# Splitting ScalarE's penalty by PSUM bank, with a wait of its own for each score product

**Profile.** The page is one execution under the profiler, slowest core; times in us unless marked ns, Lnnn a source line. Parts: engine busy times, 40 slices in busy tenths (PEclk is TensorE's granted clock), DMA queues, the critical chain, the costliest instruction groups (busy, mean ns, idle before and its releaser), DMA issues. The chain is left out here.

```text
span 1382.3 us, 35432 instructions
## 1 busy us (share of the span) xinstructions
PE 1150.8 (83%) x13621; PEld 903.0 (65%) x13621; DVE 1152.6 (83%) x2007; ACT 996.9 (72%) x1675; POOL 243.3 (18%) x623
## 2 busy tenths in 40 slices
PE   6965588889988898889888898888988988888885
PEld 4644367666776677667766677667766776666664
DVE  1123689999999999999999999999999999998883
ACT  1234388778877788778877787778877887877654
POOL 0001301221113110221022211311122201321001
PEclk9978799999999999999999999999999999999997
DMA  2100100010101000010001010101001010100000
GB/s 76 38 0 1 52 19 19 17 47 19 30 19 49 18 26 20 27 45 24 21 14 53 19 30 18 39 25 30 19 24 46 12 31 18 53 19 27 15 17 12
DMA packets 36766, 37.56 MB, mean 27 GB/s; under 512 B 5049, under 2 KB 36473, under 8 KB 36601
## 3 DMA queue, kind: packets, MB, share of 16 engines
q1 hardware_dynamic: 36600, 35.31, 8.3%
HBM read 22.80 MB, written 12.49 MB: 26 GB/s over the span
## 5 line engine op out<-in xcount | busy, mean ns | idle before, releaser
L592 PE MATMUL pair<-stack 98*128 98x128 bf16 (+1 forms) x3072 | 474.6, 247 | 152.2 <-ACT pen L910 104.3
L901 ACT ACTIVATE wT<-pair 128x768 f32<-128x768 f32 x384 | 311.4, 811 | 222.4 <-PE pair L592 220.9
L592 PEld LDWEIGHTS pair<-stack 98*128 98x128 bf16 (+1 forms) x3072 | 270.5, 98 | 281.7 <-ACT pen L910 121.6
L1049 DVE MAX8 top_a<-pair 128x8 f32<-128x746 f32 x384 | 342.3, 932 | 91.7 <-PE pair L592 90.2
L1054 DVE MATCH_REPLACE8 rest<-top_a,pair 128x746 f32<-128x746 f32 x384 | 351.7, 923 | 0.0
L592 PE MATMUL pair<-neg_big,pen 128*128 128x128 bf16 x2304 | 349.1, 220 | 0.0
L910 ACT ACTIVATE pen<-pair,top_b 128x746 bf16<-128x746 f32 x384 | 329.0, 882 | 20.2 <-DVE top_b L1060 1.2
L1060 DVE MAX8 top_b<-rest 128x8 f32<-128x746 f32 x384 | 338.7, 923 | 0.0
L592 PEld LDWEIGHTS pair<-neg_big,pen 128*128 128x128 bf16 x2304 | 226.3, 98 | 31.7 <-issue 2.3
L565 POOL CAST shift<-top_a 128x2 bf16<-128x2 f32 x192 | 37.0, 193 | 896.3 <-DVE top_a L1049 594.1
L592 PE MATMUL pair<-W_cols,wo_cols 128*128 128x128 f32 x1320 | 183.8, 285 | 0.0
(11 more groups left out here) (116 smaller groups left out, 1103.7 us busy)
## 6 DMA issues: line engine op xcount, KB each, us to landing
qk_parts<-parts SPq DMA_DIRECT2D x48, 192.0 KB, 1.9
stack<-qk_parts SPq DMA_DIRECT2D x128, 72.0 KB
stack<-qk_parts SPq DMA_DIRECT2D x128, 48.0 KB
stack<-qk_parts SPq DMA_DIRECT2D x128, 24.0 KB
x_sb<-in_x_dram SPq DMA_DIRECT2D x8, 375.0 KB
out_dram<-res SPq DMA_DIRECT2D x8, 320.0 KB
out_dram<-res SPq DMA_DIRECT2D x8, 53.0 KB
W_rows<-in_L_tok_W_dram SPq DMA_DIRECT2D x1, 320.0 KB, 3.2
```

The lines of the kernel that those rows point to most:

```text
L592: return nc.tensor.matmul(o, lhsT=l, rhs=r, start=start, stop=stop, skip_group_check=True)
L901: nc.scalar.activation(wT[:, (i // GROUP) % 2, :, i % GROUP, :].rearrange("p (f k) q -> p f k q", f=2), pair[2][:, :, 0:3 * P].rearrange(" ...
L1049: apart(nc.vector.max(top_a[:, s, :], pair[s][:, :, 0:H2])).then_inc(s_ta, 1)
```

**Old kernel.**

- median of 3 runs: 1385.78 us (1385.48 to 1385.96)
- profiled execution, its own time: 1384.05 us
- its span: 1382.3 us
- VectorE busy: 1152.6 us (83%), 2007 instructions
- TensorE busy (products): 1150.8 us (83%), 13621 instructions
- ScalarE busy: 996.9 us (72%), 1675 instructions
- GpSimd busy: 243.3 us (18%), 623 instructions
- penalty (L910): 384 operations, 329.0 us
- granted TensorE clock, mean: 0.977 of full speed

**Reference program.**

```python
N, M, DIM, HEADS, TOPK = (4, 512, 128, 8, 16)
...
qkv = x @ qkv_w.T + qkv_b
q, k, v = jnp.split(qkv, [c, 2 * c], axis=-1)
...
logits = jnp.einsum('bmd,bpd->bmp', qd * scale, kd)
_, idx = lax.top_k(logits, TOPK)
gather = jax.vmap(lambda t, i: t[i])
k_sel = gather(k, idx)
v_sel = gather(v, idx)
attn = jax.nn.softmax(jnp.einsum('bmd,bmkd->bmk', q * scale, k_sel), axis=-1)
out = jnp.einsum('bmk,bmkd->bmd', attn, v_sel)
```

**Patch.** The penalty of a tile becomes two ScalarE operations, one for each bank (373 columns each), and each adds one to `s_pen`, so every wait on this semaphore counts twice as far. Each of the two score products of a tile waits on its own: the first for the half of the first bank, the second for the half of the second. All other waits on the penalty stay at the end of a whole tile.

```diff
--- before.py
+++ after.py
@@ -724,9 +724,10 @@
                 if isinstance(b, int) and b == 0 and i == 0:
                     pe.wait_ge(s_ones, 2)
                     pe.wait_ge(s_drain, NF)
-                if not (isinstance(b, int) and b == 0 and i < 2):
-                    pe.wait_ge(s_pen, n - 1)
                 for f in range(2):
+                    if not (isinstance(b, int) and b == 0 and i < 2):
+
+                        pe.wait_ge(s_pen, 2 * n - 3 + f)
                     last = mm(pair[s][:, f, 0:H2], stack[0:RQ, u, 0, P * (i % NT):P * (i % NT + 1)],
                               stack[0:RQ, u, 1, H2 * f:H2 * (f + 1)])
                 last.then_inc(s_sc, 1)
@@ -761,7 +762,7 @@
                 before, m = steps(b, j, 2)
                 if before is not None:
                     pe.wait_ge(s_rowc, b * (TPB // 2) + before // 2 + 1)
-                    pe.wait_ge(s_pen, m + 1)
+                    pe.wait_ge(s_pen, 2 * (m + 1))
                     if not (isinstance(b, int) and b == 0 and before < 2):
                         pe.wait_ge(s_wT, m)
                     masked_half(before, 0)
@@ -774,7 +775,7 @@
 
                 if before is not None:
                     warm(b, j, WARM_MID, ALONE_MID)
-                    pe.wait_ge(s_pen, m + 2)
+                    pe.wait_ge(s_pen, 2 * (m + 2))
                     pe.wait_ge(s_wT, m + 1)
                     masked_half(before + 1, 0)
                 if i is not None:
@@ -907,8 +908,9 @@
                 act.wait_ge(s_tb, n + 1)
                 if not (isinstance(b, int) and b == 0 and i < 2):
                     act.wait_ge(s_st, n - 1)
-                nc.scalar.activation(halves(pen[:, s, 0:N]), pair[s][:, :, 0:H2], ACT.Relu,
-                                     bias=top_b[:, s, 7:8], scale=-1.0).then_inc(s_pen, 1)
+                for f in range(2):
+                    nc.scalar.activation(pen[:, s, H2 * f:H2 * (f + 1)], pair[s][:, f, 0:H2], ACT.Relu,
+                                         bias=top_b[:, s, 7:8], scale=-1.0).then_inc(s_pen, 1)
 
             def normalise(p, fb):
                 if p == HB_AT:
@@ -1056,7 +1058,7 @@
                     for s in range(2):
                         dve.wait_ge(s_rest, n + s + 1)
                         if started:
-                            dve.wait_ge(s_pen, n + s - 1)
+                            dve.wait_ge(s_pen, 2 * (n + s - 1))
                         apart(nc.vector.max(top_b[:, s, :], rest[:, s, :])).then_inc(s_tb, 1)
                 if begun(b) and j == 54:
 
```

**After the run.** About level: a run takes 0.13% more time than it did.

The changed kernel takes 1387.10 us (median of 20 runs, 1386.10 to 1388.91) against 1385.59 us (20 runs) for the kernel before: ratio 1.0013, 95% interval 1.0007 to 1.0019. The forecast was 1424 us, 38 us slower; what was measured is under 2 us.

A forecast was written before the change was run, and what follows sets the result against it. The prediction had VectorE nearly full, waiting at each pair's turn on ScalarE's penalty; 192 pairs x 0.2 us = 38 us more (12 if VectorE's cycle alone counts, 54 if ScalarE's) gave 1424 us, between 1401 and 1441.

The forecast's parts named there:

- The path: Head stage, turn of the pair: VectorE waits for the scores, which wait for ScalarE's penalty of the tile before.
- The gain of one product: Score products: the first moves under the second half of the penalty, only the other stays behind it; 0.16 us gained.
- the length of a half: Penalty on ScalarE: one half takes 573 ns, as an operation with a bias over 373 columns; two take 1146.
- the overlap of operations on ScalarE: Penalty on ScalarE: operations back to back overlap by 0.04 us, so two halves take 1.09 for 0.86, 0.22 more each tile.
- the prediction's rival: Penalty on ScalarE: second half's fixed part hides behind the first; each pair gains 0.16 us, about 1356 us; chance of faster 0.06.
- 0.06 later: Even tile's scores, on VectorE's cycle: they come 0.06 us later; 12 us over 192 pairs where that cycle alone counts.
- The odd tile's delay: Odd tile's scores: 2 x 0.22 - 0.16 = 0.28 us later, delaying the masked half and hence the exponential.
- The slack: Products after the exponential end about as GpSimd's shift arrives: roughly 0.1 us swallowed, 0.2 reaches the next penalty through ScalarE.

**Why the prediction was wrong.**

The main cause of the outcome: splitting the penalty costs the even tile (the first of each pair) 0.15 us, and the separate waits give back 0.16, one score product. With the split kept and the separate waits taken away the kernel took 1413.81 us, 28.3 us more than before (ratio 1.0206, 1.0184 to 1.0228); with both it takes 1387.10 (1.0013). Cost and gain are each about 2% and cancel.

The prediction followed the right path and set the wrong sizes.

- **The path was right.** It said that VectorE waits at the turn of each pair for the scores, which wait for the penalty. The kernel with the split penalty and without the separate waits shows it: VectorE waits 119.9 us for scores in place of 90.2, and the time is 28.3 us more.
- **The gain of one product, 0.16 us, was right** (VectorE's pass begins 1.63 us after the penalty with the separate waits, 1.79 without them), and so was the length of a half, 573 ns, taken from another operation with a bias over 373 columns.
- **The step that failed is the overlap of operations on ScalarE.** The prediction took it to be 0.04 us, because two whole penalties of 0.88 ended within 1.72, and so put a pair of halves at 1.09 us (2 x 0.573 - 0.04 is 1.11), 0.22 us more for every tile. But there the second penalty wasn't following close behind the first: it was waiting for VectorE. In the kernel before, VectorE's two last passes run from 712.15 to 713.92, and the second penalty starts at 713.95, 0.84 us after the first (713.11):

```profile
712.15 1.77 DVE L1060 MAX8 top_b<-rest 128x8 f32<-128x746 f32 x2
```

```profile
713.95 0.88 ACT L910 ACTIVATE pen<-pair,top_b 128x746 bf16<-128x746 f32 x1
```

Where VectorE was ahead, two penalties of the same kernel took 1.66 us, an overlap of 2 x 0.882 - 1.66 = 0.10:

```profile
650.28 1.76 DVE L1060 MAX8 top_b<-rest 128x8 f32<-128x746 f32 x2
```

```profile
651.42 0.38 ACT L959 ACTIVATE stack<-pair 2x256 bf16<-2x256 f32 x1
651.82 1.66 ACT L910 ACTIVATE pen<-pair,top_b 128x746 bf16<-128x746 f32 x2
```

Four halves in 1.96 us give nearly the same, (4 x 0.573 - 1.96) / 3 = 0.11. The second half therefore starts 0.46 us after the first, a tile ends at about 1.03 us in place of 0.88, and the cost is 0.15 us, not 0.22. It is not nothing either, as the prediction's rival had it, in which the whole fixed part hides (1356 us). That VectorE's pass begins at 1.63 us (1.64 before), and not 0.06 later, is this term. The Trainium skill's page "ScalarE: Activation LUTs", in "What ACT_TABLE_LOAD costs", states that back-to-back operations overlap by about 93 ns, and that a bias by pointer adds about as much. The trace comes close to both: 0.10 to 0.11 us of overlap, and 573 ns with a bias against 480 without one (the copies into `att_sc`) over the same 373 columns. From that page's formula (280 ns + 0.833 per column) an estimate of the cost of a split tile is 280 - 93 = 187 ns; the 0.15 us measured decides.
- **The odd tile's delay was put at 0.28 us and is about 0.08**: the exponential comes 2.73 us after the start of the penalty in place of 2.65. The same misread wait counts twice here: two splits cost 0.30 us, but 0.06 of that fell into the time in which ScalarE had waited for VectorE (the second penalty starts 0.84 us after the first there, 0.78 where it need not wait), so the penalties end 0.24 us later (1.96 against 1.72), and the product gives back 0.16.
- **The slack fits in size, and that is why so little came through.** The prediction let 0.1 us of the odd delay be swallowed and 0.2 reach the next penalty. Of 0.08 us, nearly all is swallowed in most pairs; it comes through in pairs 7, 9, 13 and 15 of the 24 in a batch row, counted from 0 by their penalties (+0.06 us each). These had no slack on ScalarE's side: worked out from the timeline of the kernel before, the next penalty starts 0.41 us after the copy of the shift row ahead of it on ScalarE, 0.50 in most plain pairs (no other work on VectorE and no new head at their turn), and in no pair of either kernel under 0.40; so most plain pairs have about 0.1 us to give and these next to none. After the change ScalarE comes last there: the next penalty starts 0.11 us after VectorE's pass that it waits for has ended, 0.03 before.
- **Two things were not seen.** In pair 19 ScalarE's queue has no pause between the penalty and the exponential, so there the whole lengthening of the queue passes. Before and after the change, ScalarE's timeline (735.72 is 2.68 us after 733.04, 736.56 is 2.89 after 733.67, with no idle time ahead of either):

```profile
733.04 1.72 ACT L910 ACTIVATE pen<-pair,top_b 128x746 bf16<-128x746 f32 x2
...
735.27 0.58 ACT L882 ACTIVATE qf<-pair,qkvb 128x373 f32<-128x373 f32 x1
735.72 0.83 ACT L901 ACTIVATE wT<-pair 128x768 f32<-128x768 f32 x1
```

```profile
733.67 1.96 ACT L912 ACTIVATE pen<-pair,top_b 128x373 bf16<-128x373 f32 x4
...
736.11 0.61 ACT L883 ACTIVATE qf<-pair,qkvb 128x373 f32<-128x373 f32 x1
736.56 0.85 ACT L902 ACTIVATE wT<-pair 128x768 f32<-128x768 f32 x1
```

The pair takes 6.74 us in place of 6.50. Pairs 1 and 5 lose 0.13 and 0.15 us; there too ScalarE's queue comes last (0.40 us from the copy of the shift row to the next penalty), but which of its jobs lengthen it was not taken apart. And where the next pair opens a new head, the first product used to start late, 1.03 us after the penalty in place of 0.94; now it starts late under the second half, where that is hidden, and VectorE's pass comes at 1.62 us in place of 1.71. Before and after the change, the turn to a new head:

```profile
700.82 1.72 ACT L910 ACTIVATE pen<-pair,top_b 128x746 bf16<-128x746 f32 x2
...
701.85 0.54 PE L592 MATMUL pair<-stack 96*128 96x373 bf16 x3 [0.43 <-ACT pen L910]
...
702.53 0.94 DVE L1049 MAX8 top_a<-pair 128x8 f32<-128x746 f32 x1 [0.39 <-PE pair L592]
```

```profile
701.49 1.96 ACT L912 ACTIVATE pen<-pair,top_b 128x373 bf16<-128x373 f32 x4
...
702.20 0.76 PE L592 MATMUL pair<-stack 96*128 96x373 bf16 x3
...
702.57 0.17 PEld L592 LDWEIGHTS pair<-stack 96*128 96x128 bf16 x2 [0.30 <-ACT pen L912]
...
703.11 0.94 DVE L1051 MAX8 top_a<-pair 128x8 f32<-128x746 f32 x1 [0.37 <-PE pair L592]
```

That gains 0.08 us in four pairs of each batch row. In the code the product that opens a head has a second wait ahead of it, for its operands' load. The trace of the kernel before shows the difference: in such a product the weight load carries this second wait, and the wait for the penalty is an instruction of its own ahead of it (701.75 to 701.80, the load starts at 701.82); elsewhere the load carries the wait for the penalty itself. That this makes the late start was not tried.

The sum of it, worked out from one penalty's start to the next: over a batch row of 24 pairs, -0.34 us at new heads, -0.08 in plain pairs, +0.26 in pairs 7, 9, 13 and 15, +0.52 in pairs 1, 5 and 19, in all +0.37 us of 151.1; 3.0 us over eight batch rows, where the medians differ by 1.5 and the profiled spans by 2.4.

**What to carry to other kernels.**

Before an overlap is read from two operations that stand together in a timeline, see whether the second was held by something else: set its start against the end of what it waits for, and look for a place where that was early. Splitting an operation to release a consumer sooner gains only what the consumer does between the two waits (here one product, 0.16 us), and costs one fixed part less the overlap (0.15 us); if these are equal, nothing happens, however large each is. When a total doesn't move, the time of each place in the period shows whether nothing happened or two things did.

**What the runs showed of the hardware that was not expected.**

An operation of ScalarE that adds two to a semaphore began about 0.05 us later after its last wait than the same operation adding one. This was seen in a kernel in which only the second (odd) tile of each pair has its penalty in halves, and the whole penalty of the first (even) tile adds two or one: 1.02 against 0.97 us from the start of VectorE's pass to that penalty in the pairs looked at, and 1392.96 against 1386.49 us for the kernel (ratios to the kernel before 1.0052, 1.0034 to 1.0070, and 1.0012, 1.0002 to 1.0022).

The traces show what goes with it. The operation that adds two carries no wait; a semaphore instruction of its own ahead of it does the waiting, and the operation starts 0.04 us or more after that instruction has ended (0.046 in the median). The operation that adds one carries the wait itself. No run separates the adding from the waiting, but TensorE shows the same picture with steps of one: the weight load of a product that opens a head has its wait for the penalty on an instruction ahead of it, and the product starts 1.03 us after the penalty does, in place of 0.94.

With the step of two on the odd tile's penalty and the even tile's in halves, no delay is seen: the separate wait had ended before ScalarE came to it (658.69 us, the penalty at 658.78), and it started 0.46 us after the operation ahead of it, as one half that adds one starts after another.
